# Attention outputs kept transposed and undivided in both attentions, divided by batch

## The diff under test

The banks of products are stored as they stand: `o_t` has two slots, and goes to DRAM transposed and undivided, all 128 rows of a group. `natural` is gone from both attentions, with its transposes on TensorE and its reciprocal and multiplication on VectorE. The load of a batch takes the 16 rows of outputs of each head to `o_raw`, and its row of denominators, repeated over 16 rows, to `den`. VectorE then takes the reciprocal of all of `den` (128 x 1024) and multiplies `o_raw` by it (`divide_outputs`), once for each batch and attention. The projection reads `o_raw` itself, so `attention_transposed` and the copies behind it are gone too. Waits and counts of semaphores follow; a ring of PSUM banks that would no longer come out even skips a turn.

```diff
+        o_t = sb("o_t", [P, 2, S])
...
-                    if b == B - 1 and g == NG - 1:
-                        sp.wait_ge(m_sems[1], M_ENDING + 1 + 4)
-                    else:
-                        sp.wait_ge(m_sems[1], b * M_U + (M_FIRST + g * G_M + 2 * NATURAL_AT + 1 + 4))
-                    sp.dma_start(scr["o"][b * NG + g], o_nat[:, g % 2]).then_inc(o_stored[g % 2], 16)
+                    sp.wait_ge(pv_copied, b * NG + (g + 1))
+                    sp.dma_start(scr["o"][b * NG + g], o_t[:, g % 2]).then_inc(o_stored[g % 2], 16)
...
-            def natural(mr, groups):
-
-
-                pe.wait_ge(pv_copied, groups + 1)
-                bank = mr.acquire()
-                for tt in range(TT):
-                    last = tr(bank[:, tt * P:(tt + 1) * P], o_t[:, tt * P:(tt + 1) * P], ident_f)
-                last.then_inc(m_sems[0], 1)
...
-                act.wait_ge(m_sems[0], b * M_U + (M_FIRST + (g - 1) * G_M + 2 * NATURAL_AT + 1))
+                act.wait_ge(o_stored[g % 2], b * (16 * NG // 2) + 16 * (g // 2 + 1))
                 act.wait_ge(pv_done, b * PV_STEPS + (g * NKT + SLOTS))
-                act.activation(o_t[:], pv, ACT.Copy).then_inc(pv_copied, 1)
+                act.activation(o_t[:, g % 2], pv, ACT.Copy).then_inc(pv_copied, 1)
...
-            def natural(v, mr, slot):
-
-                bank = mr.take().rearrange("p (t h c) -> p t h c", t=TT, h=HG)
-                v(dve.reciprocal(rden[:], bank[:, :, :, DK]))
-                dve.tensor_tensor(o_nat[:, slot], bank[:, :, :, 0:DK],
-                                  rden[:].unsqueeze(3).to_broadcast([P, TT, HG, DK]), ALU.mult).then_inc(m_sems[1], 1)
...
+LOAD_OUTPUTS = 16 * 2 * NG
+def load_outputs(sp, outputs, first, o_raw, den, sem):
+    for g in range(NG):
+        rows, kt = slice(g % 2 * HG * DK, (g % 2 + 1) * HG * DK), g // 2
+        of_head = outputs[first + g].rearrange("(h r) n -> h r n", r=2 * DK)
+        sp.dma_start(o_raw[rows, kt, :], of_head[:, 0:DK, :]).then_inc(sem, 16)
+        sp.dma_start(den[rows, kt, :], of_head[:, DK:DK + 1, :].to_broadcast([HG, DK, S])).then_inc(sem, 16)
+def divide_outputs(v, dve, o_raw, den, ready):
+    v(dve.reciprocal(den, den))
+    dve.tensor_tensor(o_raw, o_raw, den, ALU.mult).then_inc(ready, 1)
 def load_attention(sp, attention, x, b, inputs):
 
-    x_in, o_nat, in_dma = inputs
+    x_in, o_raw, den, in_dma = inputs
     sp.dma_start(x_in, x[b]).then_inc(in_dma, 16)
-    for g in range(NG):
-        sp.dma_start(o_nat[:, :, g * HG * DK:(g + 1) * HG * DK],
-                     attention[b * NG + (g + 1)].rearrange("p t h c -> p t (h c)")).then_inc(in_dma, 16)
+    load_outputs(sp, attention, b * NG + 1, o_raw, den, in_dma)
...
-            def attention_transposed(sr, b):
-                pe.wait_ge(in_dma, INPUTS * b + INPUTS)
-                transposed(sr, o_nat)
-
-            def project_out(sr, mr, copied):
-
-                sr.wait_released(copied)
-                project(mr, m_sems[0], o_natT, wo, D)
+            def project_out(mr, b):
+
+                pe.wait_ge(o_ready, b + 1)
+                project(mr, m_sems[0], o_raw, wo, D)
...
-                attention_transposed(sr, b + 2)
-
                 pe.wait_ge(nat_ready, b + 2)
                 transposed(sr, nat)
-                project_out(sr, mr, KT)
+                project_out(mr, b + 2)
...
+            def outputs(v, b):
+                dve.wait_ge(in_dma, INPUTS * b + INPUTS)
+                divide_outputs(v, dve, o_raw, den, o_ready)
...
+            outputs(v, 0)
             rows_x1(v, mr, 0)
             rows_xn(v, 0)
             rows_nat(v, 0)
             values(mr, 0)
             head_squares(v, 0, 2 * KT + TT)
+            outputs(v, 1)
...
             def rows_of_batch(v, mr, b, u, left, uses):
 
+                if left > 1:
+                    outputs(v, b + 2)
                 if left > 0:
                     rows_xn(v, b + 1)
                     rows_nat(v, b + 1)
...
-                    sp.wait_ge(m_sems[1], b * M_U + (g * G_M + NATURAL + M_FIRST + N_M))
-                    sp.dma_start(scr["os"][b * NG + g], o_nat[:, g % 2]).then_inc(o_stored[g % 2], 16)
-
                     sp.wait_ge(pv_done, b * PV_STEPS + ((g + 1) * TT + 2))
                     apart(sp, waits_apart)
                     load_group(next_batch(b), g)
 
+                    sp.wait_ge(pv_copied, b * NG + (g + 2))
+                    sp.dma_start(scr["os"][b * NG + g], o_t[:, g % 2]).then_inc(o_stored[g % 2], 16)
...
+                    dve.wait_ge(o_stored[g % 2], b * (16 * NG // 2) + 16 * (g // 2 + 1))
+                    apart(dve, waits_apart)
                     dve.wait_ge(pv_done, b * PV_STEPS + ((g + 1) * TT + 2))
-                    dve.tensor_copy(o_t[:], pv).then_inc(pv_copied, 1)
+                    dve.tensor_copy(o_t[:, g % 2], pv).then_inc(pv_copied, 1)
...
-    o_nat, x2, x1, in_dma = inputs
-    for g in range(NG):
-        sp.dma_start(o_nat[:, :, g * HG * DK:(g + 1) * HG * DK],
-                     scr["os"][b * NG + (g + 1)].rearrange("p t h c -> p t (h c)")).then_inc(in_dma, 16)
+    o_raw, den, x2, x1, in_dma = inputs
+    load_outputs(sp, scr["os"], b * NG, o_raw, den, in_dma)
     sp.dma_start(x2, scr["xn"][b]).then_inc(in_dma, 16)
...
-            def attention_transposed(mr):
-                for kt in range(KT):
-                    bank = mr.take()
-                    dve.tensor_copy(o_natT[:, kt, :], bank).then_inc(m_sems[1], 1)
-
-            def rows_x2(v, mr, slot, b, stored):
+            def outputs(v, b):
 
                 dve.wait_ge(in_dma, INPUTS * b + INPUTS)
+                divide_outputs(v, dve, o_raw, den, o_ready)
...
                 if more:
-                    attention_transposed(mr)
+                    outputs(v, b + 1)
...
+        "o": scratch("o", (B * NG + 1, P, S)),
...
+        "os": scratch("os", (B * NG, P, S)),
...
-        inputs = (kept_sb(ctx, "x_in", [P, TT, D]), kept_sb(ctx, "o_nat", [P, TT, D]),
+        inputs = (kept_sb(ctx, "x_in", [P, TT, D]), kept_sb(ctx, "o_raw", [P, KT, S]), kept_sb(ctx, "den", [P, KT, S]),
```

More of the change, by code:

```diff
@@ L113, in take, with skip @@
         return self.banks[(self.n - 1) % len(self.banks)]
+    def skip(self):
+        self.n += 1
     def wait_released(self, n):
@@ L679 @@
         UNITS.append((None, _tt - 1, NWIDE))
-TURN, NATURAL_STEP, ROWS_STEPS = NKT - 7, 3, (NKT - 5, NKT - 3)
+TURN, ROWS_STEPS = NKT - 7, (NKT - 5, NKT - 3)
 PER_STEP = 2
@@ L685 @@
 AHEAD = PER_STEP * (NKT - TURN)
-NATURAL_AT = PER_STEP * NATURAL_STEP
 def first_unit(j):
@@ L772, in _ @@
                         load(b + 1, g)
-            sp.wait_ge(m_sems[1], M_ENDING + 2 + 4)
-            sp.dma_start(scr["o"][B * NG], o_nat[:, 0]).then_inc(o_stored[0], 16)
+            sp.wait_ge(pv_copied, B * NG + 1)
+            sp.dma_start(scr["o"][B * NG], o_t[:, 0]).then_inc(o_stored[0], 16)
             sp.wait_ge(o_stored[0], 16 * (B * NG // 2 + 2))
@@ L1020, in _ @@
                     sr.end()
-            act.wait_ge(m_sems[0], M_ENDING + 1)
+            act.wait_ge(o_stored[0], 16 * (B * NG // 2 + 1))
             act.wait_ge(pv_done, B * PV_STEPS + SLOTS)
-            act.activation(o_t[:], pv, ACT.Copy).then_inc(pv_copied, 1)
+            act.activation(o_t[:, 0], pv, ACT.Copy).then_inc(pv_copied, 1)
         @block.vector
@@ L1130, in self_inputs_phase @@
     M_U, S_U = 2 * TT + 2 * PAIRS // BY_DVE, 2 * KT + TT + 2 * (PAIRS - PAIRS // BY_DVE)
-    M_FIRST, S_FIRST = 3 * TT, 3 * KT + TT
-    INPUTS = 16 * (1 + NG)
+    M_FIRST, S_FIRST = 3 * TT, 2 * KT + TT
+    INPUTS = 16 + LOAD_OUTPUTS
     M_ENDING = (M_FIRST + (B - 2) * M_U, M_FIRST + (B - 1) * M_U - TT)
-    S_ENDING = (S_FIRST + (B - 2) * S_U, S_FIRST + (B - 1) * S_U - KT)
+    S_ENDING = (S_FIRST + (B - 2) * S_U, S_FIRST + (B - 1) * S_U)
     with ExitStack() as ctx:
@@ L1282, in transposed @@
                         last = tr(bank[:, tt * P:(tt + 1) * P], src[:, tt, kt * P:(kt + 1) * P], ident_f)
-                    last.then_inc(s_sems[0], 1)
+                    last.then_inc(s_sems[0], 2)
+                    sr.skip()
             def project(ring, full, src, w, width):
@@ L1353, in _, with rows_copies, copies @@
             act.sem_inc(s_sems[1], N_S)
-            def copies(sr, dst, n, width=S):
+            def rows_copies(sr):
+                for kt in range(KT):
+                    bank = sr.take()
+                    sr.skip()
+                    act.activation(natT[:, kt, :], bank, ACT.Copy).then_inc(s_sems[1], 2)
+            def copies(sr, dst, n):
                 for i in range(n):
                     bank = sr.take()
-                    act.activation(dst[:, i, 0:width], bank[:, 0:width], ACT.Copy).then_inc(s_sems[1], 1)
+                    act.activation(dst[:, i, :], bank, ACT.Copy).then_inc(s_sems[1], 1)
             def stacks(sr, dst):
@@ L1527, in _ @@
             v, mr = Chain(dve, dve_steps, 0, 0), last_ring(dve, m.m_banks, m_sems, M_ENDING[0])
```

(68 more changed lines are left out.)

103 lines of the change are left out of this document (31 added, 72 removed).

## The program it belongs to

```python
def xattn(query, ctx):                      # query 512 x 256, ctx 1601 x 256 for one batch
    q, k, v = heads(query @ W_q.T + b_q), heads(ctx @ W_k.T + b_k), heads(ctx @ W_v.T + b_v)
    attn = softmax(where(mask, q @ k.T / sqrt(16), -1e9), axis=-1)
    return merge(attn @ v) @ W_o.T + b_o

def ffn(x):
    h = rms(x, n1_w)
    q, k, v = rms(heads(h @ wq.T), qn_w), rms(heads(h @ wk.T), kn_w), heads(h @ wv.T)
    attn = softmax(where(causal, q @ k.T / 4, -inf), axis=-1)
    x = x + zero_first_64_columns(merge(attn @ v) @ wo.T)
    xf = rms(x, n2_w)
    wts = top2_renormalized(softmax(xf @ gate_w.T))
    moe = sum(wts[:, e] * expert_e(xf) for e in range(4))
    return x + zero_first_64_columns(moe)

x = x + xattn(layernorm(x), ctx)
out = x + ffn(layernorm(x))
```

## Baseline

| | before |
|---|---|
| median of 3 runs | 3091.83 us (3086.01 to 3103.31) |
| profiled execution, its span | 3087.73 us, 3086.1 us |
| busy in the span: TensorE, VectorE, ScalarE, GpSimd | 87%, 66%, 57%, 10% |
| granted clock of TensorE, mean | 0.94 |

### One profiled run, no edit

One profiled execution on the slowest core, in us unless ns is written; L12 is line 12 of the kernel. 1 busy time (PEld: TensorE's weight loads), 2 busy tenths in 40 slices (PEclk: granted clock), 3 DMA queues, 4 the chain that ended last, 5 costly groups with the idle time before them and its releaser, 6 DMA issues. The chain is left out here.

```text
span 3086.1 us, 50035 instructions
## 1 busy us (share of the span) xinstructions
PE 2688.6 (87%) x16582; PEld 1572.1 (51%) x16582; DVE 2038.5 (66%) x4877; ACT 1757.6 (57%) x3180; POOL 320.0 (10%) x144
## 2 busy tenths in 40 slices
PE   5888799999999999999956774688887899999999
PEld 4666433333333333333335553344444788888887
DVE  3455788999888889999337774778776433333332
ACT  3554178888778888888817766556554222222222
POOL 2111100000000000000027675200000000000000
PEclk9999599999999999999968887799999899999999
DMA  5878913333333333332035433333333000000000
GB/s 211 321 286 310 257 40 68 70 76 64 61 62 62 62 62 71 69 75 47 4 121 170 134 130 123 93 80 85 79 81 97 21 28 28 27 28 27 27 4 11
DMA packets 113718, 283.30 MB, mean 92 GB/s; under 512 B 43843, under 2 KB 70515, under 8 KB 109555
## 3 DMA queue, kind: packets, MB, share of 16 engines
q1 hardware_dynamic: 108531, 266.23, 31.9%
q0 software_dynamic: 5008, 14.96, 1.5%
HBM read 165.30 MB, written 113.34 MB: 90 GB/s over the span
## 5 line engine op out<-in xcount | busy, mean ns | idle before, releaser
L1042 DVE TENSOR_REDUCE cross_mx<-psum 128x1 f32<-128x512 f32 x1536 | 960.4, 684 | 93.8 <-PE psum L840 78.6
L1018 ACT ACTIVATE cross_probs<-psum 128x512 f32<-128x512 f32 (+1 forms) x1664 | 860.8, 604 | 208.0 <-PE psum L855 206.3
L855 PE MATMUL psum<-cross_q_stack,cross_k_stack 50*128 50x512 f32 (+1 forms) x1248 | 493.7, 458 | 42.7 <-ACT cross_probs L1018 38.1
L840 PE MATMUL psum<-cross_k_stack,cross_q_stack 50*128 50x512 f32 (+1 forms) x1536 | 503.9, 418 | 0.4 <-DVE cross_mx L1042 0.4
L855 PEld LDWEIGHTS psum<-cross_q_stack,cross_k_stack 50*128 50x128 f32 (+1 forms) x1248 | 205.4, 181 | 460.9 <-ACT cross_probs L1018 392.9
L2045 ACT ACTIVATE expert_h<-psum 128x512 f32<-128x512 f32 x192 | 114.9, 599 | 444.5 <-PE psum L1971 444.4
L892 PE MATMUL psum<-cross_probs,cross_v_aug 128*17 128x512 f32 (+1 forms) x2496 | 331.0, 602 | 0.4 <-ACT cross_probs L1018 0.4
L1766 DVE CUSTOM_DVE_ANT_0 self_junk<-psum,causal_q 128x128 bf16<-128x128 f32 (+3 forms) x534 | 244.9, 487 | 67.4 <-PE psum L1637 29.1
L1749 ACT ACTIVATE self_probs<-psum 128x256 f32<-128x256 f32 (+3 forms) x512 | 196.4, 440 | 124.6 <-PE psum L1713 122.3
L840 PEld LDWEIGHTS psum<-cross_k_stack,cross_q_stack 50*128 50x128 f32 x1536 | 238.1, 188 | 9.7 <-DVE cross_mx L1042 7.0
L1637 PE MATMUL psum<-self_k_stack,self_q_stack 96*128 96x128 bf16 (+3 forms) x534 | 167.0, 321 | 35.8 <-DMA self_vs<-scratch_vs 19.0
(11 more groups left out here) (203 smaller groups left out, 4286.8 us busy)
## 6 DMA issues: line engine op xcount, KB each, us to landing
cross_k_stack<-scratch_k SPq DMA_DIRECT2D x144, 200.2 KB, 7.3
scratch_k<-prep_k_part SPq DMA_DIRECT2D x32, 801.0 KB, 9.3
scratch_q<-prep_q_stack SPq DMA_DIRECT2D x8, 2048.0 KB, 13.3
prep_mask_b<-mask POOLq DMA_DIRECT2D x9, 1601.0 KB, 7.2
scratch_v<-prep_v_aug SPq DMA_DIRECT2D x8, 1768.0 KB, 7.2
self_k_stack<-scratch_ks SPq DMA_DIRECT2D x36, 384.0 KB, 4.2
self_q_stack<-scratch_qs SPq DMA_DIRECT2D x36, 384.0 KB, 4.8
prep_ctx_sb<-ctx_t SPq DMA_DIRECT2D x8, 1601.0 KB, 16.3
```

Source lines behind the costliest of these rows:

```text
L840: last = mm(out, q_stack[g][half(e), r, t * P:(t + 1) * P], k_stack[g][half(e), r, lo:lo + w], start=not masked, stop=True, skip_group_che ...
L855: mm(bank[0:r, :], k_stack[g][half(hh), hh // 2, j * P:j * P + r], q_stack[g][half(hh), hh // 2, :], start=not masked, stop=True, skip_gro ...
L1018: act.activation(probs[0:r, step % SLOTS, hh, :], bank[0:r, :], ACT.Exp).then_inc(s_sems[1], 1)
L1042: dve.tensor_reduce(mx[:, tt * HG + 2 * pair + e, c:c + 1], bank[:, 0:WIDE], AX.X, ALU.max)\
```

## Timing with the edit

The edit cost 1.8% of the run time.

| | before | after |
|---|---|---|
| median | 3092.01 us (4 runs, 3086.01 to 3103.31) | 3150.94 us (4 runs, 3138.91 to 3156.58) |
| profiled execution, its span | 3087.73 us, 3086.1 us | 3138.91 us, 3137.1 us |
| busy: TensorE, VectorE, ScalarE, GpSimd | 87%, 66%, 57%, 10% | 84%, 67%, 56%, 10% |

The change makes the kernel slower: the ratio of after to before is 1.0181, with a 95% interval of 1.0139 to 1.0223. The medians lie 59 us apart and the two profiled executions 51 us: the profiled execution after is the fastest of its four, and the other three, 11 to 18 us longer, show a mean granted clock of 0.921 or 0.922 where it shows 0.929.

What follows compares the result with a forecast made beforehand. TensorE was taken to bound both attentions and the experts, a VectorE and GpSimd chain the rows between. The terms 25 + 32 + 8 - 40 gave a gain of 25 us: 3067 us, range 3025 to 3108 us.

Steps and rivals of the forecast that it cites:

- the sum: Whole kernel: 25 us from the cross attention, 32 from the self attention, 8 from the experts, minus 40: a gain of 25 us.
- The price of one reciprocal: Division of whole batches on VectorE: 1024 elements should take some 6.1 us, at 5.8 ns for an element.
- The experts: Phase after the self attention: 64 fewer transposes on TensorE, division beside a layer's matmuls, a gain of about 8 us.
- The rows between: Between the attentions: division ahead of the next norm costs 4.6 us in six batches, most of 7.3 us in two, about 40.
- The attentions: Cross attention: about 25 us back from 132 transposes removed; self attention: 32 us back from transposes and waits removed.
- The rival in the prediction: Reciprocals open in rows between (60 us) and experts (30 us), attentions give back only 50 us: 3130 us; slower given 0.16.

## Afterwards

### Why the prediction was wrong

**The outcome.** The change makes the kernel 1.0181 times as long (1.0139 to 1.0223), 3150.94 us, where 3067 us were forecast. The main cause is the reciprocal of the denominators in their new layout, repeated over 16 rows: 16 reciprocals of 128 x 1024 elements, 6.54 us each, in VectorE's fixed order, where the next batch's norm and TensorE's projection wait behind them. Before the change the same denominators of a batch lay 16 to a row in each of four groups, and their four reciprocals of 0.248 us (cross attention) took some 1.0 us. With the reciprocals alone left out, and every load and the multiplication kept, the kernel took 3077.9 us, 73 us less than the changed kernel and less than the kernel before (0.9949, 0.9923 to 0.9976). A rival, that the longer loads or a lower clock of TensorE make the later phases long, fell with that run as the main cause: its mean granted clock was 0.930, against 0.929 in the changed kernel. The loads account for a smaller part: a wait of 16.0 us for one of them stayed, and the rows between stayed 13.5 us longer than before the change. By the phases of the two profiled executions the sum, a gain of 25 us, missed a loss of 51 us by 76 us: 28 us of it in the experts, 17 us in the rows between, 31 us in the two attentions.

**The price of one reciprocal held.** It was worked out as 6.1 us from reciprocals of 4 and 16 elements (178 and 248 ns), and 6.54 us were measured, 6.4 ns for an element, where a multiplication of the same shape takes 1.225 us. The Trainium skill (page "VectorE: DVE Perf Modes", section "First, the fixed hardware budget") says that the reciprocal is an iterative divide in the pipe, repeated eight times; the measured price, 5.3 times that of a multiplication, agrees with it.

**The experts: the step that failed by most.** A gain of 8 us was forecast, since VectorE has slack there and could divide beside a layer's matmuls. Measured were 20.4 us more (703.9 to 724.3 us). The gain is there: with no division at all the experts took 695.2 us, 8.7 us less than before. But the division of 7.8 us stands beside one layer that lasts 5.9 us, and TensorE waits 2.71 us for the quotients in each of seven batches; the first batch has its division in the open, 7.9 us up to its projection. Together that is 26.9 of the 29.1 us between the experts with the division and without it. Slack over a phase is not slack at the place where the work was put; and the layer can't be measured by the records of its 24 matmuls, 0.40 us each, since they begin 0.23 us apart. With the division moved ahead of the three preceding layers, and the load of a batch issued one batch earlier, the experts took 703.7 us. So the loss came from the place of the division; nothing was left of the 8.7 us, as the first batch's division still stood in the open. With the division moved alone, they took 794.0 us, as VectorE then waited 94.2 us for loads.

**The rows between: a wait that was not in the sum.** A loss of 40 us was forecast, and 57.0 us were measured. The mechanism and most sizes were right: behind a wait for GpSimd's power the division hides 2.66 us (2.7 us forecast). By the starts of the last step of the norm (`inputs_nat`), reckoned from the start of the phase, batch 0 loses 4.7 us, and batches 2 to 6 lose 4.9 us each on average (31.2 us behind at batch 1, 55.7 us at batch 6), against 4.6 us forecast. Between batches 0 and 1 another 26.5 us are lost, as two divisions stand ahead of that norm, and ahead of the second the term that was missing from the sum: a wait of 15.75 us for the load of batch 2. Without it the loss would have been some 41 us, an estimate from these numbers. The load of batch 2 can only be issued once the rows of batch 1 are added up, and the division, put at the start of the next batch, asks for it 2 us later. Before the change TensorE took the load there, and VectorE's norm went on. The eight loads are slow besides: they cover four heads each, and ran at about 100 GB/s. The same data in four loads over eight heads cut the wait to 9.90 us; with the experts' weights out of the way it was 12.16 us.

**The attentions: right in sign, too large.** For the cross attention 25 us were forecast, 14.1 us measured: 10.5 us over 31 of its 32 groups of heads, 3.6 us behind the last one. Transposes of 22.0 us went from TensorE, but its idle time ahead of the matmuls that wait mostly for ScalarE's exponentials rose from 55.2 to 62.4 us (two rows of the profile each, 42.7 and 12.5 against 48.0 and 14.4): the engine next in line took a part back. Over the six other kernels with this cross attention the 31 groups are 6 to 12 us shorter than before. For the self attention 32 us were forecast, as the transposes and most of the waits around them; 12.3 us were measured. TensorE's waits for VectorE ahead of the products whose maxima VectorE takes grew from 16.5 us (10.3 for maxima, 6.2 for the division) to 26.1 us, all for maxima: the waits had been counted as gained, and were in part passed on. The 12.3 us are also partly chance. From one copy of a bank of products to the next, the 24 steps within a batch took 291.3 us before and 274.7 to 274.9 us in all seven executions with this self attention, a firm gain of 16.6 us. The seven steps from one batch to the next took 112.0 us before and 106.0 to 116.2 us in those seven; the changed kernel's execution has the 116.2 us.

**The rival in the prediction came nearer.** It had the reciprocals open in both later phases and put the end at 3130 us. Its reason, that VectorE's added time would lie open, is what the runs showed, with 57 us in the rows between (60 us said) and 20 us in the experts (30 us said); the attentions gave back 26 us, not 50 us. That 57 came so near to 60 is luck: some 16 us of it are the wait for the load, which the rival did not have either.

### What to carry to other kernels

Before costly arithmetic moves to another layout, count the elements that one row of the engine gets. A reciprocal of 16 elements in each of 128 rows took 0.248 us and one of 1024 took 6.54 us; the denominators of a batch came to 64 in a row before the change and to 1024 after it, as each was repeated over 16 rows, and VectorE's order put the 6.54 us in front of the steps that TensorE waits for. No run divided ahead of the repeats, so what another layout would give is not shown. Where work moves to an engine with slack, look at the stretch where it will stand, by starts on the timeline and not by means of records, and at when its data can arrive; against the kernel before, the experts lost 20 us with the division in one place, 90 us in a second without its data, and nothing there once the load came earlier. Waits that disappear with an instruction are a gain only if no other engine keeps the same pace.

### What the runs showed of the hardware

The last group of the cross attention, in which VectorE has no maxima left, took 32.7 us in some executions and 48.3 us in others of the very same instructions. The table of stretches (length, busy time and count of instructions of TensorE, its weight load, VectorE, ScalarE and GpSimd, granted clock, DMA) shows it, first for the changed kernel:

```profile
1500.00:1508.00 8.00, 7.55 (x41) 2.26 (x39) 0.00 (x0) 7.03 (x14) 0.00 (x0) 1.00 0.00 0
1508.00:1516.00 8.00, 6.63 (x35) 1.90 (x35) 0.00 (x0) 6.94 (x14) 0.00 (x0) 1.00 0.09 33
1516.00:1524.00 8.00, 6.64 (x42) 2.04 (x39) 0.00 (x0) 6.24 (x13) 0.00 (x0) 1.00 0.01 2
```

and for the kernel without reciprocals, whose cross attention is the same:

```profile
1500.00:1508.00 8.00, 7.21 (x39) 2.11 (x38) 0.00 (x0) 7.32 (x15) 0.00 (x0) 1.00 0.00 0
1508.00:1516.00 8.00, 7.62 (x26) 2.12 (x26) 0.00 (x0) 4.79 (x11) 0.00 (x0) 0.62 0.09 33
1516.00:1524.00 8.00, 7.48 (x25) 1.87 (x24) 0.00 (x0) 4.19 (x9) 0.00 (x0) 0.50 0.00 0
```

TensorE's granted clock fell from its upper level, 2.4 GHz, to the lower, 1.2 GHz (0.50), after the engine had been busy for 7.21 of the 8 us before, much as in the execution without a fall (7.55), and it stayed there with TensorE busy for 7.48 of the next 8 us. That costs 15.6 us in five of the seven profiled kernels with this cross attention. It differs between executions of the same instructions and is no part of the 77 us lost in the later phases, but it is as large as several terms of the sum. It also shows in the whole times: the four executions of the kernel with the experts' weights loaded first took 3129.26 and 3129.97 us at a mean granted clock of 0.929, and 3145.62 and 3146.36 us at 0.924 and 0.923, and the profiled one of them, at 3146.36 us, has the fall. The one profile of the kernel before shows 1.00 there; 27 of its executions run from 3079.56 us at a mean clock of 0.944 to 3108.8 us at 0.934, so its clock varies as well, but where in the execution it falls is not shown.
